# A graph network's edge sums: one matmul for the shared row, three matmuls for a tile's sums, another order of the products, fewer waits

## The diff under test

In the convolution: the matrix `hand_col` is widened with zeros from 4 to 128 columns, so that one matmul hands on the shared row; the products of a tile lie in another order in `mids`, so that the two middle attributes share one matmul on a column tile of 64; the store of a group takes five DMAs instead of two; the gather has no wait of its own for its buffer, `select` no wait for its own, and `add_up` waits for the selection once in a group; two gathers share a semaphore. In the middle stage the weights are laid out for the new order, with five matmuls as before. In the attention: one semaphore for all gathers of a buffer, the gather waits for its buffer twice in a group instead of 14 times, and the adding up waits four times instead of 14.

```diff
-        mids = ph.sb("mids", [P, DEPTH, 8, MUL])
+        mids = ph.sb("mids", [P, 8 * DEPTH + 2, MUL])
+        by_tile = mids[:, 0:8 * DEPTH].rearrange("p (t q) f -> p t q f", q=8)
-        hand_col = ph.sb("hand_col", [P, SUB_TURN, GROUP_SUBS, 4])
+        hand_col = ph.sb("hand_col", [P, SUB_TURN, GROUP_SUBS, P])
-        rows_in = [[ph.sem(f"rows_in{b}_{k}") for k in range(SUB_TILES)] for b in range(SUB_TURN)]
+        rows_in = [[ph.sem(f"rows_in{b}_{u}") for u in range(PAIRS)] for b in range(SUB_TURN)]
+                nc.vector.memset(hand_col[:], 0.0).then_inc(set_up, 1)
...
-                    sp.dma_start(rows[:, 0:8 * MUL].rearrange("(r s) (m f) -> m (r s) f", s=GROUP_SUBS, m=4),
-                                 agg_s[:, b, :, 0:2 * MUL]).then_inc(stored[b], 16)
-                    sp.dma_start(rows[:, 8 * MUL:], agg_s[0:ROWS, b, :, 2 * MUL:]).then_inc(stored[b], 16)
+                    for m, at, of in ((0, slice(0, 4), slice(0, 4)), (1, slice(4, 6), slice(0, 2)),
+                                      (2, slice(7, 8), slice(2, 3)), (3, slice(9, 10), slice(3, 4))):
+                        sp.dma_start(rows[:, MUL * at.start:MUL * at.stop].rearrange("(r s) f -> r s f", s=GROUP_SUBS),
+                                     agg_s[ROWS * m:ROWS * (m + 1), b, :, MUL * of.start:MUL * of.stop])\
+                            .then_inc(stored[b], 16)
+                    sp.dma_start(rows[:, 6 * MUL:].rearrange("(r s) (m f) -> m (r s) f", s=GROUP_SUBS, m=2)[:, :, 0:MUL],
+                                 agg_s[2 * ROWS:, b, :, 0:MUL]).then_inc(stored[b], 16)
...
                         for k in range(SUB_TILES):
-                            if has(i, b, -SUB_TURN):
-                                wait_alone(pool, mids_done, SUB_TILES * (g - SUB_TURN) + k + 1)
                             nc.gpsimd.indirect_dma_start(xg[:, b, k], None, y,
                                                          bass.IndirectOffsetOnAxis(ids[:, b, 0, k:k + 1], 0))\
-                                .then_inc(rows_in[b][k], 16)
+                                .then_inc(rows_in[b][k // 2], 16)
...
-                    pe.wait_ge(sel_done, t + 1)
+                    if k == 0:
+                        pe.wait_ge(sel_done, SUB_TILES * (g + 1))
                     pe.wait_ge(mids_done, t + 1)
-                    for m in (1, 2, 3, 0):
-                        w, of = (4 * MUL, x[:, 0:4]) if m == 0 else (2 * MUL, x[:, 3 + m::4 - m])
-                        mm = nc.tensor.matmul(a[ROWS * m:ROWS * (m + 1), 0:w].rearrange("p (q f) -> p q f", f=MUL),
-                                              sel[:, b, k, m], of, start=(j == 0), stop=False,
-                                              skip_group_check=True)
+                    for m0, m1, q0, q1 in ((1, 2, 4, 6), (2, 4, 4, 8), (0, 1, 0, 4)):
+                        mm = nc.tensor.matmul(a[ROWS * m0:ROWS * m1, 0:MUL * (q1 - q0)].rearrange("p (q f) -> p q f", f=MUL),
+                                              sel[:, b, k, m0:m1].rearrange("p m r -> p (m r)"), x[:, q0:q1],
+                                              start=(j == 0), stop=False, skip_group_check=True)
...
-                        for m in (1, 2, 3, 0):
-                            w = 4 * MUL if m == 0 else 2 * MUL
-                            mm = nc.tensor.matmul(psum_a[s % 2][ROWS * m:ROWS * m + 1, 0:w], hand_col[:, b, s, m:m + 1],
-                                                  agg_s[:, b if s > 0 else (b - 1) % SUB_TURN, (s - 1) % GROUP_SUBS, 0:w], start=False, stop=True,
-                                                  skip_group_check=True)
-                        mm.then_inc(summed, 1)
+                        nc.tensor.matmul(psum_a[s % 2][:, 0:4 * MUL], hand_col[:, b, s],
+                                         agg_s[:, b if s > 0 else (b - 1) % SUB_TURN, (s - 1) % GROUP_SUBS],
+                                         start=False, stop=True, skip_group_check=True).then_inc(summed, 1)
...
-                    if not early:
-                        dve.wait_ge(agg_done, SUB_TILES * (g - SUB_TURN) + k + 1)
...
-                        mids[:, d:d + 2, 0::7], w[:, :, 0:2],
+                        by_tile[:, d:d + 2, 3:5], w[:, :, 0:2],
...
-                            mids[:, d + h, 1:7].rearrange("p (q c) f -> p q c f", q=2),
+                            mids[:, 8 * (d + h):8 * (d + h) + 10].rearrange("p (q c) f -> p q c f", q=2)[:, :, 0:3],
... (attention)
-        rows_in = [[ph.sem(f"rows_in{b}_{k}") for k in range(TILES)] for b in range(TURN)]
+        rows_in = [ph.sem(f"rows_in{b}") for b in range(TURN)]
...
-                            if has(i, b, -TURN):
-                                wait_alone(pool, agg_done, TILES * (g - TURN) + k + 1)
+                            if k % HALF == 0 and has(i, b, -TURN):
+                                wait_alone(pool, agg_done, TILES * (g - TURN) + k + HALF)
...
-                    pe.wait_ge(msg_done, TILES * g + k + 1)
+                    for k0, k1 in PARTS:
+                        if k == k0:
+                            pe.wait_ge(msg_done, TILES * g + k1)
```

More of the change, by code:

```diff
@@ L766, in _ @@
                 nc.vector.memset(mask[:], 0.0).then_inc(set_up, 1)
+                nc.vector.memset(hand_col[:], 0.0).then_inc(set_up, 1)
                 nc.vector.memset(hand[:], 0.0).then_inc(set_up, 1)
                 nc.vector.tensor_copy(ramp, c["ramp"][:, 0:ROWS]).then_inc(set_up, 1)
-                dve.wait_ge(set_up, 3)
+                dve.wait_ge(set_up, 4)
                 for m in range(4):
@@ L832, in turn @@
                         for b in range(SUB_TURN):
-                            sp.wait_ge(stored[b], 32 * len(range(b, SUB_GROUPS, SUB_TURN)))
+                            sp.wait_ge(stored[b], 80 * len(range(b, SUB_GROUPS, SUB_TURN)))
                 in_subs(sp, turn)
@@ L844, in turn @@
                         for k in range(SUB_TILES):
-                            if has(i, b, -SUB_TURN):
-                                wait_alone(pool, mids_done, SUB_TILES * (g - SUB_TURN) + k + 1)
                             nc.gpsimd.indirect_dma_start(xg[:, b, k], None, y,
                                                          bass.IndirectOffsetOnAxis(ids[:, b, 0, k:k + 1], 0))\
-                                .then_inc(rows_in[b][k], 16)
+                                .then_inc(rows_in[b][k // 2], 16)
                 in_subs(pool, turn)
                 for b in range(SUB_TURN):
-                    for k in range(SUB_TILES):
-                        pool.wait_ge(rows_in[b][k], 16 * len(range(b, SUB_GROUPS, SUB_TURN)))
+                    for u in range(PAIRS):
+                        pool.wait_ge(rows_in[b][u], 32 * len(range(b, SUB_GROUPS, SUB_TURN)))
             @block.tensor
@@ L886, in add_up @@
                     a = psum_a[s % 2]
-                    x = mids[:, k]
+                    x = by_tile[:, k]
                     if j == 0 and not (not has(i, b, -1) and s < 2):
                         pe.wait_ge(copied, GROUP_SUBS * g + s - 1)
-                    pe.wait_ge(sel_done, t + 1)
+                    if k == 0:
+                        pe.wait_ge(sel_done, SUB_TILES * (g + 1))
                     pe.wait_ge(mids_done, t + 1)
-                    for m in (1, 2, 3, 0):
-                        w, of = (4 * MUL, x[:, 0:4]) if m == 0 else (2 * MUL, x[:, 3 + m::4 - m])
-                        mm = nc.tensor.matmul(a[ROWS * m:ROWS * (m + 1), 0:w].rearrange("p (q f) -> p q f", f=MUL),
-                                              sel[:, b, k, m], of, start=(j == 0), stop=False,
-                                              skip_group_check=True)
+                    for m0, m1, q0, q1 in ((1, 2, 4, 6), (2, 4, 4, 8), (0, 1, 0, 4)):
+                        mm = nc.tensor.matmul(a[ROWS * m0:ROWS * m1, 0:MUL * (q1 - q0)].rearrange("p (q f) -> p q f", f=MUL),
+                                              sel[:, b, k, m0:m1].rearrange("p m r -> p (m r)"), x[:, q0:q1],
+                                              start=(j == 0), stop=False, skip_group_check=True)
                     mm.then_inc(agg_done, 1)
@@ L958, in copy_out @@
                     if s == 0 and has(i, b, -SUB_TURN):
-                        act.wait_ge(stored[b], 32 * i)
+                        act.wait_ge(stored[b], 80 * i)
                     nc.scalar.activation(agg_s[:, b, s], psum_a[s % 2][:, 0:4 * MUL], ACT.Copy).then_inc(copied, 1)
@@ L993, in place_hands, with select @@
                     nc.vector.tensor_tensor(
-                        hand_col[:, b], hand[:, bass.ds(GROUP_SUBS * g, GROUP_SUBS)].unsqueeze(2).to_broadcast(shape),
+                        hand_col[:, b, :, ::ROWS], hand[:, bass.ds(GROUP_SUBS * g, GROUP_SUBS)].unsqueeze(2).to_broadcast(shape),
                         mask[:].unsqueeze(1).to_broadcast(shape), ALU.mult).then_inc(hand_done, 1)
-                def select(g, b, k, early):
+                def select(g, b, k):
```

(39 more changed lines are left out.)

## What the kernel has to compute

```python
# layer 1, per edge: h = silu(edge_scalars @ fc_w1 ..) ; w = h @ fc_w2
mid0 = w_a * xg0 * ea0                              # xg = y[src], a gathered row of 256
mid1 = w_b * einsum('euc,ec->eu', xg1, ea1) * INV_SQRT3
mid2 = (w_c * xg0)[:, :, None] * ea1[:, None, :]
mid3 = (w_d * ea0)[:, :, None] * xg1
agg = segment_sum(concat(mid0, mid1, mid2, mid3), edge_dst)
# z0a, z0b, z1a, z1b = slices of agg; two 64x64 products each; plus the self term; layer norm
# layer 2, per edge: alpha = leaky(a_i[dst] + a_j[src]); softmax over dst
out = segment_sum(xp[src] * softmax_alpha, dst)     # then layer norm, elu, residual, layer norm
```

## Where the time went without the edit

| what | value |
|---|---|
| time, median of 3 runs | 4913.52 us (4901.09 to 4922.49) |
| profiled execution: own time, span | 4911.76 us, 4910.1 us |
| PE busy | 4270.2 us (87%) |
| PE weight load busy | 2727.4 us (56%) |
| DVE busy | 3575.6 us (73%) |
| ACT busy | 1466.0 us (30%) |
| POOL busy | 3249.6 us (66%) |
| HBM traffic | 132 GB/s over the span |

### Profiler output for the unedited kernel

One profiled execution on the slowest core, in us unless ns is written; L12 is line 12 of the kernel. 1 busy time (PEld: TensorE's weight loads), 2 busy tenths in 40 slices (PEclk: granted clock), 3 DMA queues, 4 the chain that ended last, 5 costly groups with the idle time before them and its releaser, 6 DMA issues. The chain is left out here.

```text
span 4910.1 us, 119544 instructions
## 1 busy us (share of the span) xinstructions
PE 4270.2 (87%) x34290; PEld 2727.4 (56%) x34290; DVE 3575.6 (73%) x10572; ACT 1466.0 (30%) x3128; POOL 3249.6 (66%) x3446
## 2 busy tenths in 40 slices
PE   5899999999999999995996888888888888888887
PEld 4334344433343433344994666666666666666665
DVE  6777777777777777772444788878888888888786
ACT  3111111111111111111442444444434444444443
POOL 0777777777777777772324777777776777777762
PEclk7999999999999999997997888888888888888887
DMA  5444444444444444445763444444444444444441
GB/s 212 126 132 133 134 132 132 133 132 134 133 132 132 132 132 134 132 131 165 270 238 114 123 125 122 119 117 115 117 116 116 117 118 115 117 116 118 115 117 47
DMA packets 374237, 649.83 MB, mean 132 GB/s; under 512 B 124180, under 2 KB 244374, under 8 KB 374152
## 3 DMA queue, kind: packets, MB, share of 16 engines
q0 software_dynamic: 167872, 476.15, 34.4%
q1 hardware_dynamic: 206280, 172.72, 11.9%
HBM read 546.90 MB, written 101.68 MB: 132 GB/s over the span
## 5 line engine op out<-in xcount | busy, mean ns | idle before, releaser
L1970 POOL DMA_INDIRECT ord_xg<-xpa_rows,ord_meta x1666 | 1576.7, 946 | 632.2 <-issue 378.7
L848 POOL DMA_INDIRECT sub_xg<-y_rows,sub_meta x1668 | 1578.3, 946 | 520.4 <-issue 367.2
L896 PE MATMUL sub_a<-sub_mids,sub_sel 128*32 128x128 f32 (+1 forms) x13344 | 1040.8, 312 | 164.7 <-DVE sub_mids L1024 164.0
L2037 PE MATMUL ord_a<-ord_xg,ord_sel 128*128 128x264 f32 x3332 | 1115.5, 481 | 66.6 <-DVE ord_xg L2360 66.6
L2037 PEld LDWEIGHTS ord_a<-ord_xg,ord_sel 128*128 128x128 f32 x3332 | 741.8, 239 | 236.3 <-DVE ord_xg L2360 100.3
L1024 DVE TENSOR_TENSOR sub_mids<-sub_w,sub_xg 128x384 f32<-128x384 f32 x1668 | 844.0, 548 | 0.0
L1019 DVE TENSOR_TENSOR sub_mids<-sub_w,sub_xg 128x256 f32<-128x256 f32 x834 | 349.0, 418 | 561.7 <-DMA sub_xg<-y_rows,sub_meta 490.6
L896 PEld LDWEIGHTS sub_a<-sub_mids,sub_sel 128*32 128x32 f32 x13344 | 353.9, 109 | 716.0 <-issue 524.1
L960 ACT ACTIVATE sub_agg_s<-sub_a 128x256 f32<-128x256 f32 x556 | 214.0, 385 | 1695.7 <-PE sub_a L909 1690.2
L878 PE MATMUL sub_w<-sub_fc,sub_ht 64*128 64x256 f32 x3336 | 594.1, 433 | 0.3 <-issue 0.3
L1987 PE MATMUL ord_s<-ident,ord_sel 128*128 128x128 f32 x1666 | 322.4, 320 | 254.4 <-DVE ord_sel L2187 229.3
(11 more groups left out here) (184 smaller groups left out, 4342.8 us busy)
## 6 DMA issues: line engine op xcount, KB each, us to landing
sub_sum_rows<-sub_agg_s SPq DMA_DIRECT2D x139, 256.0 KB
sub_xg<-y_rows,sub_meta POOLq DMA_INDIRECT x1668, 4.4
ord_xg<-xpa_rows,ord_meta POOLq DMA_INDIRECT x1666, 2.8
ord_x_rows<-x_rows SPq DMA_DIRECT2D x119, 128.0 KB
out_dram<-ord_res SPq DMA_DIRECT2D x119, 128.0 KB
xpa_rows<-mid_proj SPq DMA_DIRECT2D x14, 924.0 KB, 5.6
lin_xt<-in_x_t_dram SPq DMA_DIRECT2D x14, 896.0 KB, 7.5
y_rows<-lin_yb SPq DMA_DIRECT2D x14, 896.0 KB, 5.2
```

The costliest lines, as they stand in the source:

```text
L848: nc.gpsimd.indirect_dma_start(xg[:, b, k], None, y, bass.IndirectOffsetOnAxis(ids[:, b, 0, k:k + 1], 0))\
L896: mm = nc.tensor.matmul(a[ROWS * m:ROWS * (m + 1), 0:w].rearrange("p (q f) -> p q f", f=MUL), sel[:, b, k, m], of, start=(j == 0), stop=False,
L1970: nc.gpsimd.indirect_dma_start(xg[:, b, k], None, xpa, bass.IndirectOffsetOnAxis(ids[:, b, k:k + 1], 0))\
L2037: nc.tensor.matmul(psum_a[b % 2][:, 0:WIDE], sel[:, b, k], xg[:, b, k], start=(k == 0), stop=(k == TILES - 1 and not has(i, b, -1)), skip_ ...
```

## On the chip

Slower: a run takes 26.1% more time than it did.

| | before | after |
|---|---|---|
| time, median of 8 runs each | 4907.06 us (4899.35 to 4922.49) | 6188.53 us (6183.1 to 6195.8) |
| ratio | | 1.2609, 95% interval 1.2591 to 1.2626 |
| span of the profiled execution | 4910.1 us | 6184.1 us |
| PE busy | 4270.2 us | 5723.1 us |
| DVE busy | 3575.6 us | 3621.8 us |

The account below looks back on a forecast made before the run. The prediction took GpSimd's gathers to bound the convolution and the TensorE, VectorE and ScalarE loop to lead the attention. It summed 4913.5 - 10 (attention waits) - 5 (semaphores) + 1 (memset) to about 4899 us, range 4868 to 4922 us.

Parts of the forecast that it names:

- off the path: Convolution: GpSimd's gathers fill the whole stage, so the new TensorE matmuls do not change its time; term 0 us.
- a cheaper sum: Convolution: summing a tile by the new matmuls was taken to cost TensorE less, changing only its idle time; 0 us.
- dearer hand-on: Convolution: the full-width matmul handing on the shared row costs TensorE more, but changes only its idle time; 0 us.
- 164 us of waiting for products: Convolution: TensorE already waits this long for products that wait for rows, so its matmuls only alter its idling.
- the 0.30 us between two gathers: Convolution: this gap belongs to the gather, not the buffer wait, so removing the waits should not shorten it; 0 us.
- The five stores in place of two: Convolution: the five store DMAs were held to act off the path, like the dropped VectorE and TensorE waits; 0 us.
- the extra memset: Ahead of the convolution: one more memset was expected to add about 1 us.
- The attention was put at 10 us of gain: Attention: ten dropped waits in each of 119 groups may give back a few ns each; estimated gain 10 us.
- TensorE's waits for messages: Attention: TensorE's four waits are those it truly needs, so its 96.0 + 61.7 us of waiting for messages stay.
- Fewer semaphores to clear: At two ends of stages: seventy fewer semaphores to clear, an estimated gain of 5 us.
- The named way to the slower side: Shared DMA engines: gather bursts and small stores delay rows, stretching groups 1.5%, to 4985 us; slower by over 0.5%: 0.07.
- 4913.5 us: Whole kernel: the starting time from which the forecast subtracted 10 and 5 us and added 1 us.

## Review

### Why the prediction was wrong

The prediction forecast 4899 us, within 0.5% of before; 6188.5 us were measured. The cause is the tile's sum by three matmuls on column tiles of 32, 64 and 32, in this order. With the four column tiles of 32 put back alone, and all else of the change kept, the kernel took 4899.17 us, 0.9982 of the time before.

The step that failed is the one that put the new matmuls "off the path", as "a cheaper sum" that would, with the dearer hand-on, "change only how long it idles". TensorE's summing was never priced; fewer matmuls were taken to be less time. It rose from 0.62 to 1.43 us a tile. Four matmuls on column tiles of 32 run beside each other and take 0.57 us together, no longer than their widest. With the 64 in their midst the tile falls into three stretches, 32, 64 and 32, of 0.33, 0.58 and 0.55 us, one after another. With every tile summed on two column tiles of 64 instead (attribute 1 from the wrong products) it took 0.59 us and the kernel, run once, 4904.03 us, so a 64 is not slow in itself. What costs is the change of shape: between shapes the next weights are loaded 0.33 to 0.58 us later, between column tiles of one shape all eight loads of a tile begin within 0.16 us. The Trainium skill states on its page "TensorEngine Tiling (Array Packing)", section Key Properties, that changing the tiling mode "(not just tile)" drains TensorE. The traces agree in that nothing of the next shape was loaded sooner than these 0.33 to 0.58 us; a drain itself is not seen in them. By an estimate from two tiles in a row, where the second adds 0.42 to 0.43 us in place of 0.57 to 0.59, beginning a stretch costs about 0.15 us. So about 0.3 us of the 0.89 that a tile lost are the two more beginnings, and some 0.6 us the overlap that is gone.

The second half of the failure is the slack. The prediction took TensorE's 164 us of waiting for products as leave for any change, though over 139 groups that is 1.2 us a group. In one group the timeline of before gives TensorE about 13.6 us: three pairs of tiles in a row at 1.00 us, six tiles alone at 0.57, six weights' matmuls at 0.63, four hand-ons at about 0.43, two hidden layers at 0.84. The gathers' group is 15.0 us. So only 1.4 us, a tenth, were free. After, by the same count: 3 x 2.58 + 6 x 1.46 + 6 x 0.63 + 4 x 0.62 + 2 x 0.84 = 24.4 us, and 24.29 us are seen from group to group. The tile sums alone add 10.1 us where 1.4 were to be had.

Of the loss of 1281 us, the one full-width matmul for the shared row is 125 to 130 us: with the four narrow ones put back alone the kernel took 6063.5 us. It too is a shape of its own between the 32s, 0.62 us for some 0.43, which in four hand-ons of 139 groups is 106 us. With the four column tiles of 32 in the tile's sum it costs nothing that can be seen, as the gathers lead. With the tile's matmuls only reordered (32, 32, 64 in even tiles, 64, 32, 32 in odd ones), so that 32s stand together, 458 us came back (5730.44 us), with the same instructions and operands.

The other steps, with the tile sums taken out of the picture:

- That the 0.30 us between two gathers belong to the gather and not to the wait ahead of it held: in the kernel with four column tiles of 32 and none of those waits, the 1668 gathers took 2097.8 us, before 2098.7 us. This is also why none of the convolution's other savings shows.
- The five stores in place of two cost nothing that can be seen, nor does the extra memset that was put at 1 us: that same kernel's convolution gathers begin at 129.9 us and end with a start at 2214.0 us, where it was 131.3 and 2216.6 us.
- The attention was put at 10 us of gain. From the first adding-up matmul to the last it took 2225.0 us before and 2222.9 us in that kernel (2219.8 us in the changed one): 2 to 5 us, from one trace of each. TensorE's waits for messages stayed, as was said: 65.7 us in the changed kernel for 66.6, and 99.7 for 100.3 ahead of its weight loads. The fewer waits are worth next to nothing.
- Fewer semaphores to clear were put at 5 us. The gap of POOL between the convolution's last gather and the middle stage's first fell from 43.74 to 40.39 us, and the time from the start of the last result to the end from 16.5 to 12.4 us. That is 7 us; that it is the clearing was not tested by itself.
- The named way to the slower side, rows that land later, did not come about: in the changed kernel VectorE waits 3.0 us in all for rows and 1792.2 us for TensorE. The price put on it, 4985 us, is 1.5% of the whole time; 1.5% of the two edge stages, 2085 and 2209 us, is 64 us, or 4963 us from the forecast. The true way, TensorE's own time, was not among the rivals.

That the gain of these small terms comes to 4899.17 us, the very number forecast, is chance in part: the attention gave less and the ends more, and the sum started from 4913.5 us, the median of three runs, where eight give 4907.06.

### What to carry to other kernels

Count the stretches of one tile shape on TensorE, not the matmuls: merging two small matmuls into one of another column width can turn one packed stretch into three. Before calling an engine off the path, price its work for one round against the leader's round; here a slack of a tenth met a tile's sum that more than doubled. Where shapes have to be mixed, put those of one shape next to each other, across tiles too.

### What the runs showed of the hardware

- A matmul on a column tile of 64 costs 0.58 us among 32s and nothing that can be seen beside another 64: one tile of two 64s takes 0.59 us, of four 32s 0.57 us, even with three of the four streaming 256 elements instead of one.
- The same instructions reordered, without any other change, are worth 458 us of 6188. By the estimate above some 0.3 us of a tile's 0.89 are the beginnings of two more stretches and the rest lost overlap; no run separated the two.
- An indirect DMA of 128 rows holds GpSimd for 0.95 us plus a gap of 0.30 us, whether a wait stands ahead of it or not (1668 of them: 2098.7 us with the waits, 2097.8 us without).
